# A graph network of four layers: the preparing stages joined in one program, tables in tiles of 128 rows, and the last stage with two buffers

### What is the reference?

```python
def attention(x):                                # layer 0, H = 8 heads of 12
    q, k, v = ((x @ W + b).reshape(N, H, 12) for W, b in (Q, K, V))
    e = (edge_attr @ We + be).reshape(E, H, 12)
    score = exp(clip((k[src] * q[dst] / sqrt(12) * e).sum(-1, keepdims=True), -5, 5))
    return segment_sum(v[src] * score, dst) / (segment_sum(score, dst) + 1e-6)

x = layernorm(x + attention(x))
x = layernorm(x + mean_layer(x))                 # neighbour mean, batch norm, relu
x = layernorm(x + convolutions(x))               # three graph convolutions
aggr = segment_sum(relu(x[src] + edge_attr), dst)    # layer 3
h = relu((x + aggr) @ W1 + b1) @ W2 + b2
x = layernorm(x + (x + relu(h)))
```

### What was edited?

`setup`, `edge_keys`, `group_starts` and `project` become one program, `prepare`. All its loads are issued at its start, most on one queue and the node rows from ScalarE's queue. Two more arrangements of the destinations come from the host: by column, and the first of each block. Sources and destinations are loaded flat, so that each of 128 partitions holds a contiguous part of the list, and the keys are made and stored in that arrangement. The five conversion passes over the lists are folded into others. The projections go in tiles of 128 nodes, and only ScalarE empties their results. `place_rows` and `place_windows` become `place`, and the table of index rows is padded from 202 to 208 rows. In `after_edges` the buffers come in pairs, the transposes read the node rows directly, the relu moves from VectorE to ScalarE, and so does the last step of the normalisation; the loop over steps is written out. Removed lines are not shown; they are those of the functions above.

```diff
...
+ROWS = 16 * -(-NB // 16)
+ROWS_P = ROWS // 2
...
+class Count:
+    def __init__(self, eng, sem):
+        self.eng, self.sem, self.n = eng, sem, 0
+    def inc(self, ins):
+        ins.then_inc(self.sem, 1)
+        self.n += 1
+        return self.n
+    def wait(self, n):
+        self.eng.wait_ge(self.sem, n)
+def prepare(nc, c, A):
     with ExitStack() as ctx:
...
+        per = GROUPS // TN
+        width = NB * COLS
+        xt = c.sums[0:D + 1, 0:N]
...
+        space = c.y_space.rearrange("p t f -> p (t f)")
+        inside = space[:, 0:width]
+        tile_i = space[:, width:2 * width].bitcast(I32)
+        local_f = c.dst_f[:, :]
+        halves = [tile[:, 0:per // 2 * EPB].rearrange("p (j e) -> p j e", e=EPB) for tile in (c.local_t, c.y_t)]
...
+        whole, last = N // P, N % P
+        steps_p = -(-whole // PT) + 1
+        groups = steps_p // PSTEPS
...
+        def at(i):
+            return (i // PSTEPS) % 2, (i % PSTEPS) * PT
+        def full(n):
+            return min(PSTEPS * PT, whole - n * PSTEPS * PT)
+        def stores(sp, table, of, n, sem):
+            first = n * PSTEPS * PT
+            k = full(n)
+            sp.dma_start(table[first * P:(first + k) * P, :].rearrange("(k p) f -> p k f", p=P), of[:, 0:k, :]).then_inc(sem, 16)
+            if n == groups - 1:
+                sp.dma_start(table[whole * P:N, :], of[0:last, k, :]).then_inc(sem, 16)
...
         with nc.Block() as block:
             @block.sync
             def _(sp):
...
+                def load(to, of, sem):
+                    sp.dma_start(to, of).then_inc(s[sem], 16)
+                def store_kv(n):
+                    sp.wait_ge(s["copied"], (n + 1) * PSTEPS)
+                    stores(sp, c.kv_table, rows[:, n % 2, :, 0:2 * D], n, stored[n % 2])
+                def store_q(n):
+                    sp.wait_ge(s["parts_made"], n + 1)
+                    stores(sp, c.q_table, parts[:, n % 2, :, :, :].rearrange("p k a f -> p k (a f)"), n, q_stored[n % 2])
+                load(first_i[:, :], A["dst_first"].to_broadcast([P, NB]), "first_loaded")
+                load(xt[0:D, :], A["x_T"], "x_loaded")
+                load(src_k, A["src"].rearrange("b p g -> (b p g)").rearrange("(q n) -> q n", q=P), "flat_loaded")
+                load(dst_k, A["dst"].rearrange("b p g -> (b p g)").rearrange("(q n) -> q n", q=P), "flat_loaded")
+                for i, k in enumerate(("k", "v", "q")):
+                    load(c.w_kvq[0:D, i, :], A[f"L0_gnn_W{k}"], "kvq_loaded")
+                    load(c.w_kvq[D:D + 1, i, :], A[f"L0_gnn_b{k}"], "kvq_loaded")
+                load(dst_i, A["dst_cols"], "dst_loaded")
+                rest = [
...
+                for to, of in rest:
+                    load(to, of, "rest_loaded")
...
+                sp.wait_ge(s["keys_made"], 1)
+                sp.dma_start(c.edge_keys.rearrange("(q n) a -> q (n a)", q=P), keys[:, :, :].rearrange("p n a -> p (n a)"))\
+                    .then_inc(s["keys_stored"], 16)
+                store_kv(0)
+                for n in range(1, groups):
+                    store_kv(n)
+                    store_q(n - 1)
+                sp.wait_ge(s["counted"], 1)
+                sp.dma_start(c.starts_d.rearrange("o (p j) -> (o p) j", j=per), start_i[0:TN, :]).then_inc(s["starts_stored"], 16)
+                store_q(groups - 1)
+                sp.wait_ge(s["starts_stored"], 16)
+                sp.dma_start(c.starts[:, :], c.starts_d).then_inc(s["starts_loaded"], 16)
...
             @block.gpsimd
             def _(pool):
...
+                pool.memset(xt[D:D + 1, :], 1.0).then_inc(s["ones_made"], 1)
...
+                pool.wait_ge(s["block_found"], 1)
+                for j in range(per):
+                    to = halves[j // (per // 2)][:, j % (per // 2), :].bitcast(I32)
+                    pool.indirect_dma_start(to, None, A["dst_rows"], bass.IndirectOffsetOnAxis(ap=block_i[:, j:j + 1], axis=0))\
+                        .then_inc(s[f"rows_loaded{j // (per // 2)}"], 16)
+                pool.wait_ge(s["multiplied"], steps_p)
+                pool.memset(c.sums[:, :], 0.0).then_inc(s["set_up"], 1)
             @block.tensor
             def _(pe):
                 pe.wait_ge(s["ones_made"], 1)
                 pe.wait_ge(s["x_loaded"], 16)
...
+                pe.sem_inc(s["set_up"], 1)
+                pe.wait_ge(s["kvq_loaded"], 16 * 6)
+                for i in range(steps_p):
+                    if i >= 3:
+                        pe.wait_ge(s["copied"], i - 2)
+                    for k in range(PT if i < steps_p - 1 else 1):
+                        first = (i * PT + k) * P
+                        size = min(P, N - first)
+                        ins = pe.matmul(ps_r[0:size, i % 3, k, 0:3 * D], xt[:, first:first + size], w, start=True, stop=True)
                     ins.then_inc(s["multiplied"], 1)
+                pe.wait_ge(s["inside_counted"], 1)
+                pe.matmul(ps[:, 0:1], ones[:, :], count[:, 0:1], start=True, stop=True).then_inc(s["summed"], 1)
             @block.scalar
             def _(act):
                 def split(n):
...
+                    k = full(n) + (n == groups - 1)
+                    query = rows[:, n % 2, 0:k, 2 * D:3 * D]
+                    act.wait_ge(s["copied"], (n + 1) * PSTEPS)
                     if n >= 2:
                         act.wait_ge(q_stored[n % 2], 16 * (n // 2))
...
+                    act.activation(parts[:, n % 2, 0:k, 0, :], query, ACT.Copy).then_inc(s["high_made"], 1)
+                    act.wait_ge(s["left_made"], n + 1)
+                    act.activation(parts[:, n % 2, 0:k, 1, :], left[:, 0:k, :], ACT.Copy).then_inc(s["middle_made"], 1)
+                act.dma_start(c.x_nodes[:, :, :], A["x"].rearrange("(t p) f -> p t f", p=TN)).then_inc(s["x_nodes_loaded"], 16)
+                for n in range(groups):
                     if n >= 2:
                         act.wait_ge(stored[n % 2], 16 * (n // 2))
...
+                        act.wait_ge(s["left_made"], n - 1)
+                    for i in range(n * PSTEPS, (n + 1) * PSTEPS):
+                        half, k = at(i)
+                        size, count_k = (P, PT) if i < steps_p - 1 else (last, 1)
                         act.wait_ge(s["multiplied"], i + 1)
...
+                        act.activation(rows[0:size, half, k:k + count_k, :], ps_r[0:size, i % 3, 0:count_k, 0:3 * D], ACT.Copy)\
+                            .then_inc(s["copied"], 1)
                     if n:
                         split(n - 1)
...
+                split(groups - 1)
             @block.vector
             def _(dve):
+                ch = Count(dve, s["chain"])
+                def then(ins):
+                    ch.wait(ch.inc(ins))
                 def split(n):
...
+                    k = full(n) + (n == groups - 1)
+                    query = rows[:, n % 2, 0:k, 2 * D:3 * D]
                     dve.wait_ge(s["high_made"], n + 1)
                     if n:
                         dve.wait_ge(s["parts_made"], n)
...
+                    dve.tensor_tensor(left[:, 0:k, :], query, parts[:, n % 2, 0:k, 0, :], ALU.subtract)\
                         .then_inc(s["left_made"], 1)
                     dve.wait_ge(s["middle_made"], n + 1)
...
+                    dve.wait_ge(s["left_made"], n + 1)
+                    dve.tensor_tensor(parts[:, n % 2, 0:k, 2, :], left[:, 0:k, :], parts[:, n % 2, 0:k, 1, :], ALU.subtract)\
                         .then_inc(s["parts_made"], 1)
...
+                def search(h):
+                    of = slice(h * (per // 2), (h + 1) * (per // 2))
+                    tile = halves[h]
+                    dve.wait_ge(s[f"rows_loaded{h}"], 16 * (per // 2))
+                    then(dve.tensor_tensor(tile, tile.bitcast(I32), bound[:, of].unsqueeze(2)
+                                           .to_broadcast([P, per // 2, EPB]), ALU.is_lt))
+                    return ch.inc(dve.tensor_reduce(edges_f[:, of], tile, AX_X, ALU.add))
...
+                then(dve.tensor_copy(c.first_dst[:, :], first_i[:, :]))
+                then(dve.tensor_tensor(below[:, :, :], c.first_dst[:, :].unsqueeze(1).to_broadcast([P, per, NB]),
+                                       bound[:, :].unsqueeze(2).to_broadcast([P, per, NB]), ALU.is_lt))
+                then(dve.tensor_reduce(block_f[:, :], below[:, :, :], AX_X, ALU.add))
+                then(dve.tensor_scalar(block_f[:, :], block_f[:, :], -1.0, 0.0, ALU.add, ALU.max))
+                dve.tensor_copy(block_i[:, :], block_f[:, :]).then_inc(s["block_found"], 1)
+                dve.wait_ge(s["flat_loaded"], 32)
+                made = ch.inc(dve.tensor_scalar(tile_i, src_k, -(TN - 1) / 2, 1.0 / TN, ALU.add, ALU.mult))
+                group_i = inside.bitcast(I32)
+                made_group = ch.inc(dve.tensor_scalar(group_i, dst_k, -(GROUP - 1) / 2, 1.0 / GROUP, ALU.add, ALU.mult))
+                ch.wait(made)
```

(173 more changed lines are left out.)

337 lines of the change are left out of this document (49 added, 288 removed).

### What does the profiler show before the change?

How to read it: one execution, slowest core, us unless ns; L and a number is a source line. 1 busy time by engine, 2 the same in 40 slices (tenths; PEclk the granted TensorE clock), 3 DMA queues, 4 the chain that set the end, 5 groups by cost and what they waited for, 6 DMA issues and landing times. The chain is left out here.

```text
span 5835.3 us, 79505 instructions
## 1 busy us (share of the span) xinstructions
PE 3271.9 (56%) x22508; PEld 3092.7 (53%) x22508; DVE 2293.0 (39%) x3944; ACT 968.2 (17%) x2461; POOL 3210.1 (55%) x3299
## 2 busy tenths in 40 slices
PE   0257777777777777599699995222222222222224
PEld 0157766677767767499699995222222222222222
DVE  3267777787778777600311111111111111111113
ACT  0112222222222222311422121000000000000001
POOL 1067777777777777400100002777777777777770
PEclk9666777666677767599799997555555555555555
DMA  6256666666666666322122332333333333333320
GB/s 79 79 124 163 165 169 160 162 166 170 161 162 166 168 169 161 98 110 117 62 115 110 118 119 74 78 78 76 76 77 76 79 77 76 77 77 77 79 68 17
DMA packets 593573, 646.59 MB, mean 111 GB/s; under 512 B 405750, under 2 KB 444149, under 8 KB 593171
## 3 DMA queue, kind: packets, MB, share of 16 engines
q1 hardware_dynamic: 462547, 399.34, 24.4%
q0 software_dynamic: 130720, 243.74, 17.7%
HBM read 588.36 MB, written 54.36 MB: 110 GB/s over the span
## 5 line engine op out<-in xcount | busy, mean ns | idle before, releaser
L987 POOL DMA_INDIRECT got<-node_table,idx x1616 | 1560.7, 966 | 1228.5 <-DMA idx<-src_in 712.0
L693 POOL DMA_INDIRECT spare<-kv_table,idx x1616 | 1582.3, 979 | 493.3 <-issue 489.4
L1004 PE MATMUL ps_seg<-onehot,msg 128*96 128x42 f32 x3232 | 557.3, 365 | 1550.5 <-ACT msg L1015 1550.5
L1004 PEld LDWEIGHTS ps_seg<-onehot,msg 128*96 128x96 f32 x3232 | 532.4, 277 | 1575.4 <-issue 1575.4
L731 PE MATMUL ps_e<-w_e,local_t 97*128 97x96 f32 x3232 | 614.7, 369 | 489.1 <-DVE key_edge L848 364.8
L1042 DVE TENSOR_TENSOR total<-got,attr 128x768 f32<-128x768 f32 x202 | 195.8, 969 | 1751.1 <-DMA got<-node_table,idx 1751.1
L731 PEld LDWEIGHTS ps_e<-w_e,local_t 97*128 97x128 f32 x3232 | 577.0, 276 | 504.0 <-issue 429.0
L1834 PE MATMUL node_ps<-spare,half_strips 125*125 125x288 bf16 x5000 | 636.1, 287 | 10.2 <-POOL spare L1788 10.2
L1834 PEld LDWEIGHTS node_ps<-spare,half_strips 125*125 125x125 fp8e4 x5000 | 617.3, 137 | 13.8 <-issue 10.4
L720 PE MATMUL ps_pair<-spare,local_t 128*125 128x250 bf16 x2500 | 519.4, 364 | 34.8 <-ACT strips L763 29.3
L763 ACT ACTIVATE strips<-ps_pair 125x500 fp8e4<-125x500 f32 x625 | 387.6, 624 | 627.3 <-PE ps_pair L720 603.1
(11 more groups left out here) (218 smaller groups left out, 2858.4 us busy)
## 6 DMA issues: line engine op xcount, KB each, us to landing
half_strips<-adjacency SPq DMA_DIRECT2D x150, 762.9 KB
local_t<-edge_attr_T_in SPq DMA_DIRECT2D x202, 384.0 KB, 7.1
attr<-edge_attr_in SPq DMA_DIRECT2D x201, 384.0 KB, 3.1
rel_row<-rel_rows SPq DMA_DIRECT2D x202, 252.0 KB
adjacency<-strips SPq DMA_DIRECT2D x25, 1525.9 KB
spare<-kv_table,idx POOLq DMA_INDIRECT x1616
got<-node_table,idx POOLq DMA_INDIRECT x1616
keys<-edge_keys SPq DMA_DIRECT2D x1250, 2.0 KB
```

Source lines behind the costliest of these rows:

```text
L693: pool.indirect_dma_start(got[:, slot, g, :], None, c.kv_table[:, :], bass.IndirectOffsetOnAxis(ap=idx[:, h, at:at + 1], axis=0))\
L987: pool.indirect_dma_start(got[:, slot, g, :], None, table[:, :], bass.IndirectOffsetOnAxis(ap=idx[:, slot, g:g + 1], axis=0))\
L1004: ins = pe.matmul(ps_seg[0:D, slot, 0:WIN], of[:, slot, g, :], onehot[:, slot, g, :], start=(g == 0), stop=(g == COLS - 1))
```

### What were the times without the change?

| what | value |
|---|---|
| median of three runs | 5845.55 us (5843.9 to 5848.97) |
| the profiled execution, its own time | 5837.06 us |
| span of its trace | 5835.3 us |
| busy in the span | PE 3271.9, DVE 2293.0, ACT 968.2, POOL 3210.1 us |
| 0 to 62 us (`setup`) | DVE busy 14.68 us, DMA share 0.58, 60 GB/s |
| 62 to 114 us (`edge_keys`) | DVE busy 12.45 us, DMA share 0.75, 48 GB/s |
| 114 to 158 us (`group_starts`) | DVE busy 27.35 us, POOL 14.98 us, DMA share 0.35, 120 GB/s |
| 2600 to 3400 us (node layers) | PE busy 744.29 us, granted clock 0.96 |
| 3600 to 5688 us (edge pass of the last layer) | POOL busy 1560.75 us, granted clock 0.50 |

### What happened to the run time?

Faster: a run takes 5.0% less time than it did.

The changed kernel took 5550.54 us (median, 5547.95 to 5552.91) against 5844.73 us in the same comparison: a ratio of 0.9497, 95% interval 0.9481 to 0.9514. That is about 294 us less; the forecast was 5575 us with 5535 to 5635 as its range. The profiled span is 5547.8 us, 287.5 us shorter than before, and the following rows tell where those went.

A forecast was written before the change was run, and what follows sets the result against it. Before the edge passes, transfers and arithmetic taking turns were the bound; in the last stage, ten strictly serial steps. 5845.6 - 157 - 44 - 70 = 5575 us, range 5535 to 5635.

The forecast's parts named there:

- Transfers of 125 and 101 rows are slow: Table stores and index rows: 128 rows spread over more DMA engines than 125; 202 index rows in 101 partitions took 34.3 us.
- transfers and arithmetic that take turns: Before the edge passes: five programs run one after the other, each with a transfer, VectorE work, then a store.
- 157 us for the joined program: Up to the index rows' request at 262.2 us: loads started at once and projections under the search save about 157 us.
- The chain on VectorE: Joined program: block numbers, keys, search, then splits interleaved with counting; estimated 105 us with waits for ScalarE and stores.
- the five splits and the counting: End of the VectorE chain in the joined program: five splits interleaved with 8 us of counting.
- 44 us for the index rows: Index rows, up to the edge pass: with 104 partitions about 16 us instead of 60, 44 us saved.
- 70 us in the last stage: Last stage, ten serial steps in 148 us: with two buffers TensorE sets the pace, 76 us, 70 saved.
- 60.9 us of its work plus 15: Last stage: TensorE's work at the lower clock, 60.9 us, plus about 15 us of start, last normalisation and store.
- The way to a slower kernel, a lower clock in the edge pass: Edge pass: TensorE granted 0.6 instead of 0.71, some 310 us more, about 5885 us; chance of slower 0.02.

### Why was the prediction right?

**The main cause.** The kernel was slow at its start because of how its transfers were cut, and at its end because ten steps followed each other without overlap. Of the 287.5 us by which the profiled span shrank, 163.5 came before the request for the index rows, 46.4 with these rows, 77.1 in the last stage and 0.5 in between. Giving the old kernel only the new shapes of transfers, its programs still in sequence, took the time to 5722.4 us, 122 us off the span ahead of the edge pass. That is the largest single cause.

**Transfers of 125 and 101 rows are slow: right, and the step that carried most.** The prediction took it that 128 rows would spread over more DMA engines than 125. With 125 node rows and 101 partitions of index rows put back into the changed kernel it took 5646.0 us, about 97 us more. In the traces the DMA share says how many of the 16 engines work:

| transfer | rows on the partitions | DMA share | GB/s |
|---|---|---|---|
| index rows, before (264 to 295 us) | 101 | 0.06 | 26 |
| table stores, before (181 to 240 us) | 125 | 0.35 | 109 |
| index rows, after (99 to 104 us) | 104 | 0.71 | 155 |
| table stores, old kernel with the new shapes (152 to 175 us) | 128 | 0.84 | 253 |
| node features of the projections, before (160 to 170 us) | 96 | 0.90 | 200 |

0.06 is one engine of 16, which alone moved 26 GB/s; 0.35 is a little over five. The Trainium skill says on its page "DMA: Bandwidth & Descriptors", section "Why a DMA increments its semaphore by 16 and not by 1", that a transfer is spread over the largest number up to 16 that divides the slowest dimension above 1 of both its access patterns. That makes 1 for 101, 5 for 125, 13 for 104 and 16 for 96 or 128. The traces agree: of 16 engines these would be 0.06, 0.31, 0.81 and 1.00, and the shares of 104, 96 and 128 rows lie some way below, as means of stretches with gaps in them. The gain is smaller than the number of engines suggests. One engine alone moved 26 GB/s, while with 104 or 96 rows each busy engine moved about 14 (155 GB/s over 0.71 of 16). The load that took 34.3 us before takes 7.1 us with 3% more bytes: a factor of 4.8, not 13.

**Short runs: a second reason, which the prediction didn't price.** Of the 122 us, 85 belong to the row counts (42.5 in the projections, 42.9 with the index rows). The other 37 us belong to the edge lists, which the old kernel moved in pieces of 32 bytes and the new one moves in one run per partition. The load of one list took 16.8 us before at 52 GB/s, and both lists together took 6.4 us at 327 GB/s. Here the number of engines was not the limit: the DMA share read 1.49 in the old load and 0.92 in the new, so all or nearly all engines worked in both. This split is read from the traces, program by program; no run changes the lists alone. These 37 us are part of the 157 that the prediction put down to transfers and arithmetic that take turns and to the stores of the tables.

**157 us for the joined program: right in size (163.5), but less of it is overlap than the words suggest.** The prediction spoke first of transfers and arithmetic that take turns. The runs split the 163.5 us up:

- 79.4 us from the shapes alone, that is 42.5 from tiles of 128 rows and 37 from the flat lists.
- 24.8 us when the old first program also stops waiting for all its loads, the node rows among them.
- 26.4 us from running the projections beside the list work. With the parts in turn inside the one program, the kernel took 5584.6 us.
- 32.9 us are what is left. They belong to the joining itself and the dropped passes, and no run separates those. Since the first two figures were measured from the old kernel and the third from the new, anything that these changes do only together is in this remainder too.

The chain on VectorE was estimated at 105 us, and the program took 98.75. This closeness is partly luck, for two errors offset each other. The sum had no term for the load of the edge lists, for which VectorE waits 14.4 us once the block numbers are found:

```profile
26.68 1.00 DVE L413 TENSOR_SCALAR spare<-flat_i 128x1616 int32<-128x1616 int32 x1 [14.43 <-DMA flat_i<-dst_in]
```

And it left 65 us for the five splits and the counting with their waits (105 less 10, 8 and 22), which took 43 us, from the end of the search at 55.7 us to the request at 98.75.

**44 us for the index rows: right (46.4).** Of this, 42.9 came with the padding from 202 to 208 rows alone: 6.7 us to land instead of 34.3, and a short store behind it. Merging the two programs gave the rest.

**70 us in the last stage: right that overlap makes it, only partly right in what sets the pace.** The prediction took TensorE at its lower clock to set the pace: 60.9 us of its work plus 15. The stage took 69.5 us. TensorE's granted clock there was 0.61 and not the 0.50 of before: in part of the steps it stood at the full 2.4 GHz, where the four products of a step took 1.22 us, and in others at 1.2 GHz, where they took 2.40 us. But from 5488 to 5512 us the chain that ended last ran through ScalarE and VectorE and not through TensorE. This is one turn of it in the timeline of the changed kernel:

```profile
5487.79 1.22 PE L1611 MATMUL ps_h<-st,w 96*96 96x500 f32 x4
...
5496.71 1.90 ACT L1645 ACTIVATE rows<-h,ln_shift,ln_rstd 125x96 f32<-125x96 f32 x5 [0.46 <-DVE ln_shift L1682]
...
5498.51 0.55 ACT L1636 ACTIVATE r<-ps_n 125x480 f32<-125x480 f32 x1
5499.09 0.66 DVE L1671 SCALAR_TENSOR_TENSOR h<-x_nodes,r 125x480 f32<-125x480 f32 x1 [1.64 <-ACT r L1636]
...
5501.95 1.90 ACT L1645 ACTIVATE rows<-h,ln_shift,ln_rstd 125x96 f32<-125x96 f32 x5 [0.46 <-DVE ln_shift L1682]
...
5513.25 2.40 PE L1611 MATMUL ps_h<-st,w 96*96 96x500 f32 x4 [1.50 <-DVE st L1658]
...
5518.88 2.29 PE L1611 MATMUL ps_h<-st,w 96*96 96x500 f32 x4
```

ScalarE writes the rows of a step, and only behind them in its queue comes its relu of the next step, which VectorE's residual, statistics and scale factors and then the next rows wait for. A turn of this loop takes 5.24 us. Where TensorE is fast it waits for VectorE (1.50 us ahead of the products at 5513 us), whose queue has the sum for a later step behind the scale factors of this one. From 5513 to 5532 us, at the lower clock, TensorE leads, with about 5.5 us for a step. From the first rows to the last a step took 5.30 us on average, where 60.9 us of work in ten steps make 6.1. That two different loops lie so near each other is luck. By these rows a TensorE at full clock throughout would still have been held at 5.24 us for a step by the other loop.

Overlap is what made the gain: with the same buffers and engines but the steps in turn, the stage took 123.8 us, and the kernel 5605.1 us. That leaves 54.3 us for the overlap of a step's products with the normalisation of the step before, and 22.8 us for the rest of the change. Of that rest the traces show where it lies, though no run separates it. From the end of a step's rows to its successor's first product the old kernel took 3.1 us, for a copy, the transposes and a sum. With the steps in turn it is 0.15 us, since the copy is gone and the other two run ahead. Moving the last step of the normalisation to ScalarE cost time, 1.90 us a step instead of 1.29.

**The way to a slower kernel, a lower clock in the edge pass, did not happen.** The stretch had a granted clock of 0.71 before and after, and the edge passes and node layers took 5366.7 and 5366.2 us.

### What carries over to other kernels?

Look at the DMA share of a stretch in which only one transfer runs: 1/16 or 5/16 means that its row count divides badly. Padding it or choosing another tile height costs little; here it gave a factor of 2.3 in GB/s for the table stores (125 to 128 rows) and of 4.8 in time for the index rows (101 to 104). If the share is high and the GB/s are low, look at the length of the runs instead: pieces of 32 bytes moved at 52 GB/s, long runs at 327. A first stage that waits for all its loads waits for the slowest one; give each consumer the semaphore of its own data. Only then look at overlap: here it was worth 26 us of 163 at the start, but 54 of 77 in a loop of ten steps whose chain runs through three engines.

### What did the runs show that was not expected?

A small conversion on VectorE, 128x42, took 0.19 us before and 4.93 us in the changed kernel, as its timeline shows:

```profile
1.29 5.30 POOL L302 MEMSET sums<- 1x6250 f32 x1
...
1.64 0.15 DVE L401 CAST third<-third_i 128x1 f32<-128x1 int32 x1
1.71 4.93 DVE L402 CAST iota<-iota_i 128x42 f32<-128x42 int32 x1
1.80 4.85 DVE L403 CAST bound<-bound_i 128x10 f32<-128x10 int32 x1
```

Both conversions end when GpSimd's fill of one partition does. The Trainium skill's page "SBUF — State Buffer", section "SBUF: two separate sides", describes a pair of ports that VectorE and GpSimd share, held by one of them for a whole instruction; of VectorE's instructions it names those in a two-port mode or with two inputs in SBUF. These two rows fit that if such a conversion runs in a two-port mode, which no run here shows. Not every conversion is held up: one of 128x1 at 1.64 us took 0.15 us beside the same fill. The delay cost next to nothing here, since the data for the following instruction came at 6.9 us.
